# A recommender attention kernel: category rows gathered 104 at a time, with five token transposes for two chunks

## What was changed

A chunk's 2 by 78 category rows for one t are dealt out anew. 52 rows of each of the two groups make a gather of 104 rows (`tok_main`, one for each t of a chunk); the 26 rows left of each of four groups make another gather of 104 rows, for two chunks together (`tok_rest`). Two chunks have six gathers in place of eight. `turn` transposes the main tile for each chunk and the rest tile in even chunks only, and `ps_x` has a place for each of the two chunks. The row numbers must move to other partitions, so they are multiplied by 0/1 matrices on TensorE (two matmuls for main, four for rest, between the key products and the value products of the start) and copied back by VectorE before the first gather. GpSimd builds these matrices with two more memsets and three more selects. In the loop GpSimd has three gathers a step, one before `multiply_numbers`, one before `add_bias` and one before `multiply_skip`.

```diff
+MAIN_GROUP = 2 * CAT_ROWS // 3
+REST_GROUP = CAT_ROWS - MAIN_GROUP
+WIDE = G * MAIN_GROUP
+BLOCKS = 2 * G
+PAIRS = CHUNKS // 2
...
+                def gather_main(c, t):
+                    if c >= 4:
+                        pool.wait_ge(x_turned, c - 3)
+                    pool.indirect_dma_start(
+                        out=tok_main[:, c, t, :], out_offset=None, in_=tab_rows,
+                        in_offset=bass.IndirectOffsetOnAxis(ap=row_main[:, c, t:t + 1], axis=0),
+                    ).then_inc(main_in[c % 4], 16)
+                def gather_rest(m, t):
+                    if m >= 2:
+                        pool.wait_ge(x_turned, 2 * m - 3)
...
+                def gather_next(i, k):
+                    m, odd = (i + 3) // 2, (i + 3) % 2
+                    if 1 <= m < PAIRS:
+                        if odd == 0:
+                            if k < 2:
+                                gather_main(2 * m, k)
+                            else:
+                                gather_rest(m, 0)
+                        elif k == 0:
+                            gather_rest(m, 1)
+                        else:
+                            gather_main(2 * m + 1, k - 1)
...
+                nc.gpsimd.memset(place_main[:], 0.0)
+                nc.gpsimd.memset(place_rest[:], 0.0)
...
-                pool.wait_ge(idx_step, 5)
-                gather(0, range(NT))
+                pool.wait_ge(main_idx, 1)
+                for t in range(T):
+                    gather_main(0, t)
+                pool.wait_ge(rest_idx, 1)
+                for t in range(T):
+                    gather_rest(0, t)
                 pool.wait_ge(num_loaded, 16)
                 multiply_numbers(0)
                 add_bias(0)
-                gather(1, range(NT // 2))
+                for t in range(T):
+                    gather_main(1, t)
                 for i in STEPS:
-                    if ahead3:
-                        if ahead3 >= 2:
-                            pool.wait_ge(x_turned, ahead3 - 1)
-                        gather(ahead3, range(NT // 2, NT))
+                    gather_next(i, 0)
                     if ahead2:
                         multiply_numbers(ahead2)
+                    gather_next(i, 1)
+                    if ahead2:
                         add_bias(ahead2)
+                    gather_next(i, 2)
                     if past2 is not None:
                         multiply_skip(past2)
-                    if ahead3 is not None and ahead3 >= 2:
-                        pool.wait_ge(x_turned, ahead3 - 1)
-                        gather(ahead3, range(NT // 2))
                     if past2 is not None:
                         multiply_worth(past2)
...
-                    for g in range(ng):
-                        nc.tensor.transpose(ps_x[:, g * TOK:g * TOK + CAT_ROWS],
-                                            tok_cat[:, c, g, :, :].rearrange("p t e -> p (t e)"), ident[0:CAT_ROWS, 0:CAT_ROWS])
+                    nc.tensor.transpose(x[:, :, 0:MAIN_GROUP], tok_main[:, c].rearrange("p t e -> p (t e)"), ident[0:WIDE, 0:WIDE])
+                    if c % 2 == 0:
+                        nc.tensor.transpose(ps_x[:, 0:BLOCKS * TOK].rearrange("p (n x) -> p n x", n=BLOCKS)[:, :, MAIN_GROUP:CAT_ROWS],
+                                            tok_rest[:, m].rearrange("p t e -> p (t e)"), ident[0:WIDE, 0:WIDE])
...
+                pe.wait_ge(idx_step, 5)
+                pe.wait_ge(places_made, 2)
+                for g in range(G):
+                    last = nc.tensor.matmul(ps_s[0:WIDE, 0:CHUNKS * T], place_main[0:MAIN_GROUP, g, :],
+                                            row_f[0:MAIN_GROUP].rearrange("p (c g t) -> p g c t", g=G, t=T)[:, g],
+                                            start=(g == 0), stop=(g == G - 1), skip_group_check=True)
+                last.then_inc(idx_placed, 1)
+                for k in range(BLOCKS):
+                    last = nc.tensor.matmul(ps_x[0:WIDE, 0:PAIRS * T], place_rest[:, k, :],
...
-                nc.vector.tensor_scalar(row_sb[:], cat_f, base_f, None, ALU.add).then_inc(idx_step, 1)
+                nc.vector.tensor_scalar(row_f[:], cat_f, base_f, None, ALU.add).then_inc(idx_step, 1)
+                dve.wait_ge(idx_placed, 1)
+                nc.vector.tensor_copy(row_main[:].rearrange("p c t -> p (c t)"), ps_s[0:WIDE, 0:CHUNKS * T]).then_inc(main_idx, 1)
+                dve.wait_ge(idx_placed, 2)
+                nc.vector.tensor_copy(row_rest[:].rearrange("p m t -> p (m t)"), ps_x[0:WIDE, 0:PAIRS * T]).then_inc(rest_idx, 1)
```

More of the change, by code:

```diff
@@ L37 @@
 NUM_ROWS = J * NUM_NUM
+MAIN_GROUP = 2 * CAT_ROWS // 3
+REST_GROUP = CAT_ROWS - MAIN_GROUP
+WIDE = G * MAIN_GROUP
+BLOCKS = 2 * G
+assert BLOCKS * REST_GROUP == WIDE and CHUNKS % 2 == 0
+PAIRS = CHUNKS // 2
 PARTS = -(-GROUPS * J // P)
@@ L91, in recsys_attention @@
         neg_f = sb("neg_f", [CAT_ROWS, COLS])
-        row_sb = sb("row_sb", [CAT_ROWS, COLS], U32)
+        row_f = sb("row_f", [CAT_ROWS, COLS])
+        row_main = sb("row_main", [WIDE, CHUNKS, T], U32)
+        row_rest = sb("row_rest", [WIDE, PAIRS, T], U32)
+        place_main = sb("place_main", [CAT_ROWS, G, WIDE])
+        place_rest = sb("place_rest", [CAT_ROWS, BLOCKS, WIDE])
         num_in = sb("num_in", [G * NUM_ROWS, CHUNKS * T + 2 * E])
         num_sb, num_w, num_b = num_in[:, 0:CHUNKS * T], num_in[:, CHUNKS * T:CHUNKS * T + E], num_in[:, CHUNKS * T + E:]
-        tok_cat = sb("tok_cat", [CAT_ROWS, CHUNKS, G, T, E])
+        tok_main = sb("tok_main", [WIDE, CHUNKS, T, E])
+        tok_rest = sb("tok_rest", [WIDE, PAIRS, T, E])
         tok_num = sb("tok_num", [G * NUM_ROWS, 2, T, E])
@@ L145, in recsys_attention @@
         idx_step = sem("idx_step")
+        places_made = sem("places_made")
+        idx_placed = sem("idx_placed")
+        main_idx = sem("main_idx")
+        rest_idx = sem("rest_idx")
         mul_done = sem("mul_done")
         num_ready = sem("num_ready")
-        gathered = [sem(f"gathered{k}") for k in range(2)]
+        main_in = [sem(f"main_in{k}") for k in range(4)]
+        rest_in = [sem(f"rest_in{k}") for k in range(2)]
         x_turned = sem("x_turned")
@@ L187, in chunks_at, with token_cols @@
             return [i - lag if 0 <= i - lag < CHUNKS else None for lag in range(-AHEAD, PAST + 1)]
+        def token_cols(c):
+            return slice(c % 2 * G * TOK, (c % 2 + 1) * G * TOK)
         def even(ng):
@@ L209, in _ @@
             def _(pool):
[L210 to L217, removed]
+                def gather_main(c, t):
[8 more added lines that the diff above has]
+                        pool.wait_ge(x_turned, 2 * m - 3)
+                    pool.indirect_dma_start(
+                        out=tok_rest[:, m, t, :], out_offset=None, in_=tab_rows,
+                        in_offset=bass.IndirectOffsetOnAxis(ap=row_rest[:, m, t:t + 1], axis=0),
+                    ).then_inc(rest_in[m % 2], 16)
+                def gather_next(i, k):
[10 more added lines that the diff above has]
+                            gather_main(2 * m + 1, k - 1)
                 def multiply_numbers(c):
@@ L267, in _ @@
                                         pattern=[[F, J]], channel_multiplier=-1)
+                nc.gpsimd.affine_select(out=place_main[:], in_=place_main[:], compare_op=ALU.not_equal, fill=1.0, base=0,
+                                        pattern=[[-MAIN_GROUP, G], [1, WIDE]], channel_multiplier=-1).then_inc(places_made, 1)
+                nc.gpsimd.affine_select(out=place_rest[:], in_=place_rest[:], compare_op=ALU.not_equal, fill=1.0, base=MAIN_GROUP,
+                                        pattern=[[-REST_GROUP, BLOCKS], [1, WIDE]], channel_multiplier=-1).then_inc(blank, 1)
+                pool.wait_ge(blank, 3)
+                nc.gpsimd.affine_select(out=place_rest[:], in_=place_rest[:], compare_op=ALU.is_ge, fill=0.0, base=-MAIN_GROUP,
+                                        pattern=[[0, BLOCKS], [0, WIDE]], channel_multiplier=1).then_inc(places_made, 1)
                 for x in x_diag:
@@ L276, in _ @@
                 add_bias(0)
-                gather(1, range(NT // 2))
+                for t in range(T):
+                    gather_main(1, t)
                 for i in STEPS:
                     ahead3, ahead2, ahead1, this, past1, past2, past3, past4 = chunks_at(i)
-                    if ahead3:
-                        if ahead3 >= 2:
-                            pool.wait_ge(x_turned, ahead3 - 1)
-                        gather(ahead3, range(NT // 2, NT))
+                    gather_next(i, 0)
                     if ahead2:
                         multiply_numbers(ahead2)
+                    gather_next(i, 1)
+                    if ahead2:
                         add_bias(ahead2)
+                    gather_next(i, 2)
                     if past2 is not None:
                         multiply_skip(past2)
-                    if ahead3 is not None and ahead3 >= 2:
```

(40 more changed lines are left out.)

## The computation

```python
B, NUM_NUM, NUM_CAT, VOCAB = (2048, 13, 26, 1250)
E, L, H = (64, 3, 2)                 # F = 39 tokens of 64 elements a sample

def _interact(x, wq, wk, wv, wo, wres):
    ...                              # Q, K, V = x @ w.T, cut into two heads of D = 32
    scores = jnp.einsum('bqhd,bkhd->bhqk', Q, K) / jnp.sqrt(jnp.float32(D))
    attn = jax.nn.softmax(scores, axis=-1)
    out = jnp.einsum('bhqk,bkhd->bqhd', attn, V).reshape(b, f, e)
    return out @ wo.T + x @ wres.T

num_emb = num_features[:, :, None] * W_num[None] + b_num[None]
cat_emb = cat_tables[jnp.arange(NUM_CAT), cat_features]
x = jnp.concatenate([num_emb, cat_emb], axis=1)
for l in range(L):
    x = _interact(x, W_Q[l], W_K[l], W_V[l], W_O[l], W_Res[l])
logits = x.reshape(x.shape[0], -1) @ W_final.T + b_final
return jax.nn.sigmoid(logits.squeeze(-1))
```

## Where the time went without the edit

| what | value |
| --- | --- |
| time, median of 3 runs | 280.76 us (280.43 to 281.32) |
| the profiled execution: its own time / span of its slowest core | 283.34 us / 281.4 us |
| spans of cores 0 to 3 / 4 to 7 in it | 272.9, 281.4, 276.3, 277.5 / 268.9, 267.9, 269.0, 268.7 us |
| busy share of the slowest core's span | PE 90%, VectorE 79%, ScalarE 79%, GpSimd 55% |
| gathers (line 214) | 86, mean 997 ns each on GpSimd |
| idle of GpSimd before `gain` (line 252), waiting for `worth` | 85.2 us in all, 22 products |
| chain that ended last | PE 82%, GpSimd 1%, DMA 1% |

### Its profile

One profiled execution on the slowest core, in us unless ns is written; L12 is line 12 of the kernel. 1 busy time (PEld: TensorE's weight loads), 2 busy tenths in 40 slices (PEclk: granted clock), 3 DMA queues, 4 the chain that ended last, 5 costly groups with the idle time before them and its releaser, 6 DMA issues.

```text
span 281.4 us, 7152 instructions; the slowest of 8 cores (267.9 to 281.4 us)
## 1 busy us (share of the span) xinstructions
PE 253.9 (90%) x2655; PEld 234.2 (83%) x2655; DVE 221.1 (79%) x624; ACT 223.5 (79%) x556; POOL 155.1 (55%) x187
## 2 busy tenths in 40 slices
PE   4387899999999999999999999999999999999851
PEld 4375889999899898988988999889889899998741
DVE  7451468879898898798988987989889889889762
ACT  2234489898898898988989989889889899998740
POOL 6888156385484674855846747548467444202230
PEclk9996599999999999999999999999999999999965
DMA  3000000000000000000000000000000000000000
GB/s 71 12 14 15 6 13 8 9 9 8 9 8 9 11 9 8 9 8 9 8 9 11 9 8 9 8 10 9 9 11 8 8 6 2 1 2 3 0 0 0
DMA packets 3651, 2.66 MB, mean 9 GB/s; under 512 B 2230, under 2 KB 3490, under 8 KB 3618
## 3 DMA queue, kind: packets, MB, share of 16 engines
q0 software_dynamic: 2752, 1.73, 3.0%
q1 hardware_dynamic: 617, 0.28, 0.6%
q10 hardware_dynamic: 249, 0.20, 0.3%
HBM read 2.20 MB, written 0.00 MB: 8 GB/s over the span
## 4 chain that ended last, share of the span: by engine, by line
PE 82%; DVE 4%; ACT 4%; issue 4%; POOL 1%; another core or an unknown queue 1%; DMA 1%; POOLq 0%; DVEq 0%
PE ps_s L371 21%; PE ps_y L386 14%; PE ps_val L321 10%; PE ps_t L362 8%; PE ps_key L339 6%; PE ps_y L321 6%; PE ps_key L343 5%; PE ps_key L340 5%; PE ps_worth L321 4%; ACT mix L601 2%; DMA tok_cat<-in_tables,row_sb 1%; PE ps_x L312 1%; POOL tok_cat L214 1%; ACT probs L609 1%
## 5 line engine op out<-in xcount | busy, mean ns | idle before, releaser
L214 POOL DMA_INDIRECT tok_cat<-in_tables,row_sb x86 | 85.8, 997 | 30.5 <-issue 19.0
L252 POOL TENSOR_TENSOR gain<-probs,worth 78x468 f32<-78x468 f32 (+1 forms) x22 | 30.5, 1386 | 85.2 <-ACT worth L529 85.2
L371 PE MATMUL ps_s<-keys,x_diag 128*78 128x78 f32 x774 | 68.2, 239 | 6.0 <-issue 5.9
L371 PEld LDWEIGHTS ps_s<-keys,x_diag 128*78 128x78 f32 x774 | 62.3, 154 | 10.9 <-issue 9.8
L601 ACT ACTIVATE mix<-ps_t,same 117x312 f32<-117x312 f32 (+1 forms) x132 | 60.6, 522 | 4.1 <-PE ps_t L362 4.1
L694 DVE TENSOR_REDUCE top<-ps_s 78x6 f32<-78x234 f32 x129 | 45.4, 390 | 20.6 <-PE ps_s L371 20.3
L609 ACT ACTIVATE probs<-probs 78x468 f32<-78x468 f32 (+1 forms) x66 | 38.3, 584 | 22.2 <-DVE probs L701 17.6
L676 DVE TENSOR_REDUCE den<-probs 78x12 f32<-78x468 f32 (+1 forms) x66 | 40.9, 623 | 12.5 <-ACT probs L609 10.0
L386 PE MATMUL ps_y<-mix,vals 117*64 117x117 f32 x688 | 45.0, 272 | 1.3 <-ACT mix L601 1.2
L701 DVE TENSOR_TENSOR probs<-ps_s,top 78x234 f32<-78x234 f32 x129 | 45.0, 387 | 0.1
L339 PE MATMUL ps_key<-x_hi,key_hi 128*128 128x234 f32 (+1 forms) x132 | 42.2, 320 | 2.1 <-ACT x_hi L529 2.1
(11 more groups left out here) (105 smaller groups left out, 487.9 us busy)
## 6 DMA issues: line engine op xcount, KB each, us to landing
tok_cat<-in_tables,row_sb POOLq DMA_INDIRECT x86
key_in<-in_w_key ACTq DMA_DIRECT2D x1, 144.0 KB, 2.7
val_in<-in_w_val SPq DMA_DIRECT2D x1, 144.0 KB, 3.5
res_w<-in_wres_t SPq DMA_DIRECT2D x2, 32.0 KB
num_in<-in_num ACTq DMA_DIRECT2D x1, 52.4 KB
fin_in<-in_w_fin SPq DMA_DIRECT2D x1, 41.8 KB
cat_sb<-in_cat SPq DMA_DIRECT2D x1, 27.1 KB
fin_b<-in_b_fin ACTq DMA_DIRECT2D x1, 0.3 KB
```

The lines of the kernel that those rows point to most:

```text
L214: pool.indirect_dma_start(out=tok_cat[:, c, n // T, n % T, :], out_offset=None, in_=tab_rows, in_offset=bass.IndirectOffsetOnAxis(ap=row_s ...
L371: last = nc.tensor.matmul(ps_s[0:QROWS, k:k + H * F], x_diag[n][:, g, j, :, :].rearrange("p t q -> p (t q)"), keys[n][:, g, j, :, :].rearr ...
```

## Measured

Change in run time: -3.3%.

| | kernel before | changed kernel |
| --- | --- | --- |
| median | 281.04 us (280.43 to 282.59, 4 runs) | 272.05 us (271.88 to 272.36, 4 runs) |
| ratio to before | 1 | 0.9673 (95%: 0.9632 to 0.9714) |
| profiled execution: time / span of its slowest core | 283.34 / 281.4 us | 272.1 / 270.3 us |
| spans of cores 0 to 3 | 272.9, 281.4, 276.3, 277.5 us | 269.2, 269.7, 269.2, 269.8 us |
| spans of cores 4 to 7 | 268.9, 267.9, 269.0, 268.7 us | 269.2, 270.2, 270.3, 269.7 us |

The change made the kernel 3.3% faster, about 9 us. The two rows of spans say where: cores 4 to 7 needed 268 to 269 us before and need a little more now; what went is the excess of cores 0 to 3. The metric is the slowest core, so the excess was the time.

A forecast was written before the change was run, and what follows sets the result against it. The prediction took TensorE to bound the loop and the start to be on the path: 280.8 + 1.7 (start) + 0.2 (wider gathers) - 0.3 (TensorE's savings) = 282.4 us, range 279.9 to 284.5.

The forecast's parts named there:

- The step that failed: Loop, GpSimd: the gather saved each step, about 1 us, gives nothing, as GpSimd waits that much longer for `worth`.
- The bound: Loop: TensorE is the bound, busy 53.84 of 55.00 us, with GpSimd busy only 35.58.
- The start, counted at 1.7 us: Before chunk 0 is turned: placement matmuls, VectorE's copy and handovers make the first gather start 1.7 us later, near 6.6.
- the placement matmuls: Start, TensorE: new matmuls behind the last key product (ending at 5.88), two at about 0.2 us.
- Gathers and transposes: 104-row gathers: perhaps 0.1 us longer each, 0.4 for chunk 0; fewer transposes save 0 to 0.8 us, counted 0.3.
- The skip product: Loop, behind a third gather: ends near 129.5 instead of 128.28; slack absorbs this if the gather stays near 1 us.
- the 0.99 us of waiting: Loop: VectorE waits 0.99 us for TensorE, up to 130.54; this slack takes up the skip product's delay.
- the prediction's terms: Whole kernel: 1.7 for the start, plus 0.2 for wider gathers, minus 0.3 for TensorE's savings, on 280.8 us.
- the 1.9 counted: Start: 1.7 us for the later first gather and 0.2, half of the possible 0.4 for chunk 0's wider gathers.
- The prediction's way to the other side: 12.83 to 45 us, clock 0.84: half the loss back (about 2 us) plus cheaper transposes give 279.8 us; faster 0.2.

## Afterwards

### Why the prediction was wrong

The prediction was 282.4 us, 279.9 to 284.5, slower at 0.58. The time is 272.05 us.

**The main cause of the outcome, which the prediction did not have.** In the kernel before, GpSimd issued its gathers in pairs, the second 1.26 to 1.30 us after the first. On four cores of one half of the chip, TensorE's semaphore increments that fell due within 1.6 us behind the second gather came up to 1.09 us late (284 of 308); on the other four none did. When it was the increment of the layer 0 scores, VectorE started 0.76 us after the scores had ended, and the step took 11.3 us in place of 10.7. Beside core 6 the 16 full steps of the slowest core took 8.6 us more, 14 of them by 0.6 us each, and 3.3 us were lost before them (its first `gain` starts at 54.72, that of core 6 at 51.47) and 0.5 us behind them: that is its 281.4 us against 269.0. How much of the 3.3 us is late signals is not shown: its granted clock from 12.83 to 45 us was 0.84, that of core 6 was 0.89. The changed kernel has 1.6 to 1.9 us between gathers, and its cores have 269.2 to 270.3 us. With nothing but a useless memset of 0.44 us between the two old gathers, the kernel took 272.21 us, the same gain; with the old gathers spaced by the numeric operations it took 273.45 us; with the new, wide gathers put back to back it took 278.79 us. Why the increments are held up is open, and so is whether they would be without the recording.

**The step that failed.** The prediction said: GpSimd is busy only 35.58 us of 55, so the gather that a step saves "lies off the path and should give nothing". GpSimd's time does lie off the path, and its wait for `worth` did grow, from 74.9 to 100.2 us on core 6. But the argument took an engine's instructions to act on others only through their end. These act by when they start: the distance between two of them decided how late TensorE's signals came (1.3 us apart, up to 1.09 us late; 1.6 us or more apart, late at all in 3 of the 512 that have a record). The change also stood other work between the gathers, and the sum had no term for that.

**The bound was read from the wrong core.** "In the loop TensorE is the bound: it is busy 53.84 of 55.00 us" was read from core 1, where steps took 11.3 us. The count beside the busy time was the warning: 594 matmuls, where core 6 did 626 in the same time at the same granted clock. The spans by core (281.4 beside 269.0 us) were on the table too, and no term of the sum asked for those 12 us. A forecast for a slowest core needs the reason why it is the slowest.

**The start, counted at 1.7 us: direction right, size too low.** The first gather starts 2.6 us later and the first `gain` 2.4 us later (51.47 to 53.83, core 6). The mis-sized terms are the placement matmuls, 0.92 us where 0.4 was counted, key products that ended at 6.12 and not at 5.88, and 0.33 us from VectorE's copy to the gather. VectorE's last index operation took 1.46 us while GpSimd ran its selects, where it had taken 0.26, but it ended at 5.27, before TensorE came to the placement at 6.05, so it was not on the path. The page "SBUF — State Buffer" of the Trainium skill, in "SBUF: two separate sides", has VectorE and GpSimd share a port pair as an exclusive lock, for VectorE operations with two SBUF inputs among others, and TensorE wait on nobody's port. The VectorE product that lengthened beside GpSimd's agrees (`probs`, 0.64 to 1.29 us beside two products); TensorE's matmuls did keep their pace beside the gathers (the 12 score matmuls took 1.03 us on core 1 and 1.00 on core 6), and it was their signals that were late.

**Gathers and transposes: right.** A gather of 104 rows took 1023 ns where one of 78 took 997, 0.03 us more where 0.1 was allowed for. A full step went from 10.69 to 10.67 us in the mean on core 6, 0.2 us over 16 of them; 0.3 had been counted over 22 chunks.

**The skip product: right in its outcome, by another slack.** It ends 5.1 us behind the first gather's start where it ended 4.1 behind it, VectorE sums it at once, and then still waits 0.2 us for TensorE or nothing. No step stalls. But the 0.99 us of waiting that the prediction took for slack was the late score signal itself; on core 6 VectorE waited 0.33 us at that place.

**The end, not foreseen: about 1.6 us less.** After the last `gain` the kernel before needs 7.97 us on core 6 and the changed one 6.33. In the trace GpSimd closes with a drain that takes 7.56 us after 86 gathers and 5.75 after 66, and the other engines wait for it. The prediction had no term for this. (The drain ends 2.4 us behind the landing of the output before, 0.4 us behind it after, and on core 0 of the changed kernel the output lands last.)

**Without the late signals the sum comes near, in part by luck.** On core 6, whose steps were short in both kernels, the kernel went from 269.04 to 270.27 us, 1.2 us slower; the prediction's terms give 1.6. The start cost 2.4 us and not the 1.9 counted, the stretch from the first to the last `gain` got 0.5 us longer and not 0.3 shorter (the last step alone took 3.93 us where it had taken 3.30), and the end gave back 1.6 us that nobody had counted, so the errors cancel. The prediction's way to the other side was a start that sees less of the low clock. The low clock did go on core 6, from a granted 0.89 between 12.83 and 45 us to 1.00, but the core still ended 1.2 us later.

### What to carry to other kernels

When the cores of one program differ by more than a per cent at the same granted clock, first look for a signal that comes late on the longer ones: compare, core against core, the end of a matmul group with the start of its reader, and the count of instructions in equal windows, not the busy share. If GpSimd issues indirect DMAs in bursts while TensorE is dense, stand other GpSimd work that is needed anyway between them; here 1.6 us from start to start did it and 1.3 did not. Then look where the moved work lands: two GpSimd products beside a VectorE product of two SBUF operands doubled that product, and the step was 0.33 us longer.

### What the runs showed of the hardware

- Late increments of TensorE. After a gather that starts 1.25 to 1.3 us behind another, increments due within 1.6 us come late by up to 1.8 us, on the four cores of one half and never on the other in the loop: 284 of 308 and 0 of 308 before, 250 of 252 and 0 of 246 with three wide gathers together. On core 1 those due right behind the second gather's start (0.05 to 0.65 us) stand at its start + 0.76 to 0.82 us, and the later ones at its start + 1.56 to 1.69. The half was cores 0 to 3 in one execution and cores 4 to 7 in the others.
- What holds the increments up is open. They were not tied by any run to the writing of the descriptors (the gather's 1.0 us on GpSimd) rather than to the packets that run 1.65 to 2.1 us behind its start, nor is it known why one half is spared. A gather without its transfer was not tried, nor distances between 1.50 and 1.61 us. The few gathers 1.45 to 1.50 us behind another, at the head of the loop of the kernel before, still had late increments behind them (4 of 12, up to 0.68 us).
- Lost records. The half with the late increments is also the half where the trace lacks semaphore records, and it does so with spaced gathers too: 3097 of 4800 DMA landings are recorded on cores 4 to 7 of the changed kernel, 4767 on cores 0 to 3. Whether recording has a part in the lateness no run shows.
- GpSimd's closing drain grows with the gathers: 7.56 us for 86, 5.75 us for 66, 0.09 us each.
- A memset on GpSimd of 0.12 us between two gathers leaves their distance at 1.29 us: it fits into the 0.27 to 0.30 us of issue time. The time stayed within 1% (ratio 1.0053).
